# Mixing stage of a vision tower: work of two consecutive pairs interleaved in eleven steps, with the PSUM banks dealt anew

### What is the reference?

```python
zxbcdtdl = hidden_states @ in_proj_w.T + in_proj_b       # hidden_states: layernorm(h)
z, xBC = zxbcdtdl[..., :DIM], zxbcdtdl[..., DIM:DIM + CONV_DIM]
dt = zxbcdtdl[..., DIM + CONV_DIM:DIM + CONV_DIM + H]
dl = zxbcdtdl[..., DIM + CONV_DIM + H:].reshape(B, T, H, NL)
xp = jnp.pad(xBC, ((0, 0), (K - 1, 0), (0, 0)))
xBC = _silu(sum((xp[:, i:i + T, :] * conv_w[:, i] for i in range(K))))
x, Bm, Cm = ...                                          # parts of xBC
dt = _softplus(dt + dt_bias)
v = x * dt[..., None]
g = -jnp.exp(A_log)[None, None, :] * dt
lam = _softplus(L[None, None] * dl)
gc = jnp.cumsum(g, axis=1).transpose(0, 2, 1)
decay = jnp.exp(jnp.where(causal, gc[:, :, :, None] - gc[:, :, None, :], -jnp.inf))
lam_ts = jnp.take_along_axis(lam.transpose(0, 2, 1, 3), lvl[None, None], axis=3)
att = jnp.einsum('btgn,bsgn->bgts', Cm, Bm) * decay * lam_ts
y = jnp.einsum('bhts,bshp->bthp', att, v) + x * D[None, None, :, None]
yz = y.reshape(B, T, DIM) * _silu(z)
y = yz * jax.lax.rsqrt(jnp.mean(yz * yz, axis=-1, keepdims=True) + EPS) * norm_w
h = h + y @ out_proj_w.T + out_proj_b
```

### Which lines change?

Turn i now holds the heads and the output of pair i (`mixes`), the projections, convolution, decays and weights of pair i + 1 (`follows`), and the fetch and normalisation of pair i + 2 (`fetches`), in eleven steps on each engine. Turn -1 only prepares pair 0; the last turn only mixes pair 10. Two projections (an x tile and a z tile) share a bank, and two such banks alternate; transposed x and the decays share the single bank `ps_xT`, the head products have the single bank `ps_fm`. `att_block` has four buffers. The residual goes through `stream` in DRAM and comes back, and the level rows are stored by GpSimd's queue instead of SyncE's. The amounts of arithmetic stay.

```diff
--- before.py
+++ after.py
...
-        ps_turned = space.ps(stack, "mx_ps_turned", [128, 512])
-        ps_fm = [space.ps(stack, f"mx_ps_fm{b}", [128, 512]) for b in range(2)]
-        ps_decay = space.ps(stack, "mx_ps_decay", [128, 512])
+        ps_chan = [space.ps(stack, f"mx_ps_chan{b}", [128, 2, 256]) for b in range(2)]
+        ps_xT = space.ps(stack, "mx_ps_xT", [128, 512])
+        ps_fm = space.ps(stack, "mx_ps_fm", [128, 512])
+        ps_out = [space.ps(stack, f"mx_ps_out{h}", [128, 512]) for h in range(2)]
         ps_level = space.ps(stack, "mx_ps_level", [128, 512])
-        ps_decays = [ps_decay, ps_fm[0]]
-        ps_levels = [ps_level, ps_fm[1]]
-        ps_chan = ps_fm + [ps_decay, ps_level]
-        ps_dtl = space.ps(stack, "mx_ps_dtl", [128, 512])
-        ps_out = [space.ps(stack, f"mx_ps_out{h}", [128, 512]) for h in range(2)]
-        SS = KE * G2
+        ps_misc = space.ps(stack, "mx_ps_misc", [128, 512])
+        ps_levels = [ps_level, ps_misc]
+        QK = BOTH
...
+            def spread_first(i):
+                sp.wait_ge(att_ready, DC * (i + 1) + 2)
+                for g in range(BLOCKS):
+                    sp.wait_ge(y_ps_ready, GROUPS * i + g + 1)
...
+            def high(i, j, n, mixes):
+                p, side = (0, n) if n < 2 else (n - 1, 0)
+                act.wait_ge(fm_ready, FM_PAIRS * j + p + 1)
...
+                if n >= 2:
+                    m = n - 2
+                    if mixes:
+                        act.wait_ge(projected, GROUPS * i + m // 2 + 1)
+                        act.wait_ge(squares_ready, GROUPS * i + m // 2 + 1)
...
+            def smooth(j, n):
+                act.wait_ge(conv_done, CONV_TILES * j + n + 1)
...
+            def shrink(j, n):
+                cols = (CHUNKS[n][1] - CHUNKS[n][0]) * BOTH
+                act.wait_ge(decay_ps_ready, DC * j + n + 1)
+                if n >= 2:
+                    act.wait_ge(att_ready, DC * j + n + 1)
+                act.activation(decay[:, n % 2, 0:cols], ps_xT[0:R, 0:cols], ACT.Exp).then_inc(decay_ready, 1)
...
+            def turn(i, mixes, follows):
+                j = i + 1
+                for s in range(STEPS):
+                    if mixes and 2 <= s < GROUPS + 2:
+                        square(i, s - 2)
+                    if follows and s == 1:
+                        grow(j)
+                        log_grown(j)
+                        act.activation(table[:, :], one[0:1, :], ACT.Silu)
+                        high(i, j, 0, mixes)
+                        high(i, j, 1, mixes)
+                    if follows and s >= 3:
+                        smooth(j, 2 * s - 6)
+                        smooth(j, 2 * s - 5)
+                        high(i, j, 2 * s - 4, mixes)
+                        high(i, j, 2 * s - 3, mixes)
+                    if follows and s >= GROUPS:
+                        for n in CHUNKS_AT[s - GROUPS]:
+                            shrink(j, n)
+                if follows:
+                    smooth(j, CONV_TILES - 2)
+                    smooth(j, CONV_TILES - 1)
+                if mixes:
+                    act.wait_ge(sumsq_ready, i + 2)
...
+            def convolve(j, n, root):
+                for c in range(TAPS - 1):
+                    for k in range(n, n + 2):
+                        if c == 0:
+                            v.wait_ge(fm_read, FM_TILES * j + (k if k < 2 else 2 * k - 2) + 1 + 4)
...
+            def weigh(i, j, n, mixes):
+                if n == 0:
+                    v.wait_ge(qk_ready, j + 1)
+                a, b = CHUNKS[n]
+                now = decay[:, n % 2, 0:(b - a) * BOTH].rearrange("p (t h) -> p t h", h=HEADS)
+                v.wait_ge(decay_ready, DC * j + n + 3)
...
+            def attention(i, j, n, mixes):
+                a, b = CHUNKS[n]
+                cols = (b - a) * BOTH
+                v.wait_ge(weighed_ready, DC * j + n + 1)
+                v.wait_ge(level_ps_ready, DC * j + n + 1)
+                if n == 0 and mixes:
+                    for p in range(BLOCKS):
+                        v.wait_ge(block_ready[p], 16 * SPT * (GROUPS // BLOCKS) * (i + 1))
...
+            def values(i, g):
+                if g >= 2:
+                    v.wait_ge(y_ps_ready, GROUPS * i + g - 1 + BLOCKS)
+                if g == 0:
+                    v.wait_ge(dt_copied, i + 1)
+                v.wait_ge(xT_ready, GROUPS * i + g + 1)
+                v.tensor_tensor(vals[:, g % 2], ps_xT[0:R, :].rearrange("p (c h d) -> p c h d", c=2, h=GROUP),
...
+            def gate(i, k):
+                v.wait_ge(y_ps_ready, GROUPS * i + k + 1 + BLOCKS)
+                if k >= 2:
+                    v.wait_ge(squares_added, (GROUPS - 1) * i + k - 1)
...
+            def turn(i, mixes, follows, fetches):
+                j = i + 1
+                root = iter(())
+                if mixes:
+                    v.tensor_copy(dt_now[:, :, :], soft[:, :, 0:HEADS]).then_inc(dt_copied, 1)
+                if fetches:
+                    front(i + 2)
+                for s in range(STEPS):
+                    if mixes and s < GROUPS:
+                        values(i, s)
+                    if mixes and 3 <= s <= GROUPS + 1:
+                        add_squares(i, s - 2)
+                    if mixes and 1 <= s <= GROUPS:
+                        gate(i, s - 1)
+                    if follows:
+                        if s == 1:
+                            dtl_begin(j)
+                            convolve(j, 0, root)
+                        if s == 2:
+                            dtl_grown(j)
+                            dtl_soft(j)
+                            dtl_decay(j)
+                        if s == 3:
+                            dtl_levels(j)
+                        if s == 4:
+                            dtl_totals(j)
+                        if s == 5:
+                            query_keys(j)
+                        if s >= 3 and s < STEPS - 1:
+                            convolve(j, 2 * s - 4, root)
+                    if fetches:
+                        if s in (6, 7):
+                            front_shares(i + 2, [s - 6])
+                        if s == 7:
+                            v.wait_ge(moments_ready, 2 * (i + 2) + 2)
+                            root = front_root(i + 2)
+                    if follows and s == 9:
+                        weigh(i, j, 0, mixes)
+                        weigh(i, j, 1, mixes)
+                        attention(i, j, 0, mixes)
+                        attention(i, j, 1, mixes)
+                    if fetches and s == 9:
+                        assert next(root, True)
+                        front_normed(i + 2)
+                        front_biased(i + 2)
+                    if follows and s == 10:
+                        weigh(i, j, 2, mixes)
+                        attention(i, j, 2, mixes)
+                        weigh(i, j, 3, mixes)
+                        attention(i, j, 3, mixes)
+                        convolve(j, 2 * s - 4, root)
+                        weigh(i, j, 4, mixes)
+                        attention(i, j, 4, mixes)
+                if mixes:
+                    v.wait_ge(out_ready, i + 1)
+                    v.tensor_reduce(sumsq[:, :], ps_fm[0:R, 0:4].rearrange("p (h m) -> p h m", h=2), AX.X, ALU.add).then_inc(sumsq_ready, 1)
+                if fetches:
+                    front_turned(i + 2)
+                if mixes:
+                    v.wait_ge(rms_ready, i + 1)
...
+            def project(j, p, tiles):
+                pe.wait_ge(fm_read, FM_TILES * j + 2 * max(p, 1) + 2)
+                for side, tile in enumerate(tiles):
+                    out = ps_chan[p % 2][:, side, 0:G2]
...
             def turn_x(i, g):
                 if g == 0:
                     pe.wait_ge(decay_ready, DC * (i + 1) + 2)
-                    pe.wait_ge(xs_ready, CONV_TILES * (i + 1))
-                if g == 1:
-                    pe.wait_ge(att_ready, DC * (i + 1) + 2)
-                if g >= 2:
-                    pe.wait_ge(vals_ready, GROUPS * i + g - 1)
-                out = (ps_decay, ps_level)[g % 2]
+                else:
+                    pe.wait_ge(vals_ready, GROUPS * i + g)
+                pe.wait_ge(xs_ready, CONV_TILES * i + 4 + 2 * g)
...
             def heads(i, g):
                 pe.wait_ge(vals_ready, GROUPS * i + g + 1)
-                pe.wait_ge(block_ready[g % 2], 16 * SPT * (GROUPS // 2 * i + g // 2 + 1))
-                if g >= 2:
-                    pe.wait_ge(y_read, GROUPS * i + g)
+                pe.wait_ge(block_ready[g % BLOCKS], 16 * SPT * (GROUPS // BLOCKS * i + g // BLOCKS + 1))
+                pe.wait_ge(y_read, GROUPS * i + g + 1)
+                if g == 0:
+                    pe.wait_ge(sumsq_ready, i + 1)
...
             def project_out(i, g):
                 pe.wait_ge(yz_ready, GROUPS * i + g + 1)
+                if g == 0:
+                    pe.wait_ge(out_read, i + 1)
...
```

(215 more changed lines are left out.)

260 lines of the change are left out of this document (99 added, 161 removed).

### Where does the old version spend its time?

How to read it: one execution, slowest core, us unless ns; L and a number is a source line. 1 busy time by engine, 2 the same in 40 slices (tenths; PEclk the granted TensorE clock), 3 DMA queues, 4 the chain that set the end, 5 groups by cost and what they waited for, 6 DMA issues and landing times. The chain is left out here.

```text
span 2103.5 us, 37164 instructions
## 1 busy us (share of the span) xinstructions
PE 1662.6 (79%) x11554; PEld 1445.5 (69%) x11554; DVE 1342.7 (64%) x3618; ACT 779.5 (37%) x1993; POOL 436.2 (21%) x513
## 2 busy tenths in 40 slices
PE   5869710799997489889889889898897446999798
PEld 3548600799997467667678667676685346888798
DVE  4655522666664577688677777776775474676577
ACT  1223203454452436356255263463561221343211
POOL 1220145121120301012022021020200156222153
PEclk8888655899999679889979899898898568999999
DMA  5530036332221201112112012011110312333132
GB/s 185 232 125 1 0 114 215 109 126 88 83 91 47 51 19 39 39 31 44 34 32 49 25 35 50 22 40 38 32 31 26 109 31 77 123 105 111 61 85 61
DMA packets 136230, 148.26 MB, mean 70 GB/s; under 512 B 61498, under 2 KB 115966, under 8 KB 133770
## 3 DMA queue, kind: packets, MB, share of 16 engines
q1 hardware_dynamic: 102180, 72.71, 12.4%
q0 software_dynamic: 27360, 50.55, 8.2%
q10 hardware_dynamic: 6576, 23.78, 3.0%
HBM read 79.65 MB, written 55.02 MB: 64 GB/s over the span
## 5 line engine op out<-in xcount | busy, mean ns | idle before, releaser
L1696 DVE SCALAR_TENSOR_TENSOR mx_xs<-mx_padded,mx_taps,mx_xs 128x228 f32<-128x228 f32 x594 | 232.2, 448 | 10.4 <-ACT mx_xs L1552 8.2
L1157 PE MATMUL x_ps_up<-x_rowsT_hi,x_up_hi 128*128 128x256 f32 (+1 forms) x668 | 196.0, 293 | 36.1 <-DVE x_rowsT_lo L1076 12.9
L1872 PE MATMUL mx_ps_fm<-mx_att_block,mx_vals 114*64 114x114 f32 x1408 | 165.9, 390 | 51.3 <-DMA mx_att_block<-mx_att 50.2
L1157 PE MATMUL x_ps_up<-x_rowsT_lo,x_up_hi 128*128 128x256 f32 (+1 forms) x668 | 191.6, 287 | 0.0
L1157 PE MATMUL x_ps_up<-x_rowsT_hi,x_up_lo 128*128 128x256 f32 (+1 forms) x668 | 191.1, 286 | 0.0
L1881 PE MATMUL mx_ps_out<-w_out,mx_zs 128*114 128x256 f32 x704 | 178.4, 397 | 3.8 <-DVE mx_zs L1770 3.8
L1872 PEld LDWEIGHTS mx_ps_fm<-mx_att_block,mx_vals 114*64 114x64 f32 x1408 | 115.5, 160 | 86.6 <-DMA mx_att_block<-mx_att 43.7
L1571 ACT ACTIVATE mx_y<-mx_zs 128x456 f32<-128x456 f32 x88 | 51.4, 584 | 325.5 <-DVE mx_zs L1770 325.5
L1881 PEld LDWEIGHTS mx_ps_out<-w_out,mx_zs 128*114 128x114 f32 x704 | 120.8, 181 | 57.3 <-issue 27.7
L1157 PEld LDWEIGHTS x_ps_up<-x_rowsT_hi,x_up_hi 128*128 128x128 f32 (+1 forms) x668 | 127.7, 191 | 44.5 <-issue 28.3
L1492 POOL TENSOR_TENSOR mx_mark<-mx_mark 1x1 f32<-1x1 f32 x11 | 4.9, 442 | 727.9 <-DVE mx_index L1592 638.1
(11 more groups left out here) (317 smaller groups left out, 4903.9 us busy)
## 6 DMA issues: line engine op xcount, KB each, us to landing
x_rows<-slot_rows SPq DMA_DIRECT2D x52, 256.0 KB, 2.7
expert_rows<-x_result SPq DMA_DIRECT2D x48, 256.0 KB, 2.2
mx_att_block<-mx_att SPq DMA_DIRECT2D x264, 45.1 KB
slot_rows<-tk_zeros ACTq DMA_DIRECT2D x9, 1024.0 KB, 6.3
expert_rows<-tk_zeros ACTq DMA_DIRECT2D x9, 1024.0 KB, 9.7
x_up_raw<-in_w_in POOLq DMA_DIRECT2D x8, 1024.0 KB
x_down_raw<-in_w_out POOLq DMA_DIRECT2D x8, 1024.0 KB
tk_patches<-in_patches SPq DMA_DIRECT2D x22, 342.0 KB
```

Of the source, the lines that this page charges most:

```text
L1157: ins = pe.matmul(out, wt[p][:, u, k, m * 128:m * 128 + w], xt[:, k, :], start=(k == 0 and c == 0), stop=(k == KE - 1 and c == 2))
L1696: v.scalar_tensor_tensor(dst, padded[:, n % RING, :, c:c + SEQ], taps[:, n, c:c + 1], dst, ALU.mult, ALU.add).then_inc(conv_step if c < TA ...
L1872: ins = pe.matmul(ps_fm[g % 2][low * HD:(low + 1) * HD, m * G2 + h * R:m * G2 + (h + 1) * R], vals[:, g % 2, h, n, :], att_block[:, g % 2, ...
```

### What were the times without the change?

| | before |
|---|---|
| time, median of 3 runs | 2106.58 us (2099.7 to 2110.61) |
| the profiled execution's own time | 2105.28 us |
| its span | 2103.5 us |
| TensorE matmuls busy | 1662.6 us, 79% |
| VectorE busy | 1342.7 us, 64% |
| ScalarE busy | 779.5 us, 37% |
| GpSimd busy | 436.2 us, 21% |

### What was expected?

The prediction took TensorE to bound the mixing stage. Ten turns with some 17 us idle instead of 10 were to lose about 50 us, with filling and draining about even: 2155 us, range 2070 to 2215.

### What happened to the run time?

Run time went up by 6.5%.

The changed kernel takes 2243.41 us (2240.52 to 2248.28) against 2108.6 us of the kernel before: a ratio of 1.0648, 95% interval 1.0617 to 1.0678. The profiled execution has a span of 2239.0 us.

The account below looks back on a forecast made before the run.

Parts of the forecast that it names:

- Slower, because idle time rises: Full turns: TensorE idles some 17 us instead of 10, a turn takes about 87 to 89 us; chance of slower 0.69.
- The softplus chain: Steps 1 to 3: 16 us of serial VectorE and ScalarE work; TensorE has 5 us of work meanwhile, so 11 idle.
- The seam: Between two pairs: the dt projection waits for the result of the pair before, about 3 us.
- The decay chunks: Steps 8 to 10: these chunks wait behind the convolution, about 3 us.
- The slow clock: TensorE: short idle leaves a slow clock, as 0.57 around the wait ahead of the first heads shows; no time given.
- Filling and draining: Start and end of the interleaving: about 55 and 45 us, against one pair and part of the old front about even.
- The sum: Whole kernel: ten turns lose about 50 us, start and end are about even, giving 2155 us.
- The way to the other side: TensorE in the turns: work counted as serial overlaps, idle falls to 5 us a turn, about 2055 us; faster 0.25.

### Why was the prediction right in its cause and too low in its size?

The main cause of the outcome (2243.41 us, 6.5% slower) is where the softplus of the next pair's dt stands in the in-order lists. ScalarE runs it ahead of the first two evacuations, VectorE stops at their convolution, and TensorE's third step begins with the total (the running sums of the decays), which needs the softplus. With the two evacuations put ahead of the softplus and the total one step later, no work changed, the kernel took 2112.6 us, 0.5% slower than before; the turn fell from 95.6 to 83.7 us, where the kernel before has 83.3.

The prediction had this cause. The step that failed is its sum. It put 7 us more idle TensorE time into a turn (17 instead of 10), entered only 50 us of these 70 for ten turns, took TensorE's busy time as unchanged, and took filling and draining as even. Measured were 10.2 us more idle time a turn, 2.1 us more busy time, and 15.7 us more for filling and draining.

- **Slower, because idle time rises: right.** The prediction set about 17 us of idle TensorE time a turn against 10 before. The trace has 20.4 against 10.2. The old gaps did close: of the 102.5 us in ten turns, 45.7 were waits for the DMA of the attention weights and 20.3 for evacuations, and the longest waits of the changed kernel hold neither. The prediction's turn of 82.4 us with 72 us busy came from a window that leaves out the first 11 us of the first turn; whole turns take 83.3 us with 73.1 busy, and the idle time is the same.
- **The softplus chain of 16 us that idles TensorE for 11: right.** From the first softplus operation (1065.27) to the last result of the chain (1079.8) pass 14.5 us, and TensorE waits 7.15 + 2.99 = 10.1 us in them. The prediction counted three table loads in the chain, one too many: one of the three stands ahead of the chain (at 1054.84 us), run while ScalarE waited. Those in the chain measure 1.28 us each. This agrees with the 1283 ns that the Trainium skill gives in "ScalarE: Activation LUTs", section "What ACT_TABLE_LOAD costs". Nothing is added to it here: the operations on either side of a load are 1.31 us apart (1068.01 to 1069.32).
- **The seam, where one turn meets the next, about 3 us: too small.** TensorE waits 3.7 us for the result of the pair before, and 1.1 us for the last exponential.
- **The decay chunks (decays and attention weights, five chunks at the end of a turn), about 3 us: too small.** The third chunk's levels waited 5.0 us, because VectorE put the first two chunks behind a convolution whose tiles ScalarE evacuated late. With these chunks moved ahead of the convolution alone the kernel took 2170.28 us, and the turn was 6.9 us shorter: 4.3 us of waiting, and 2.6 us of slow matmuls behind it.
- **The slow clock: named, but given no time.** Busy time for the same matmuls is 751.4 us in ten turns instead of 730.7, so 2.1 us a turn. With the two waits of the softplus chain filled by useless matmuls the kernel took 2230.64 us instead of 2243.41, the granted clock behind the waits was 1.00 instead of 0.50, and the projections there started 0.11 us apart instead of 0.21. So idling there costs 1.8 us a turn beyond the idle time itself, as a mean; the matmuls directly behind the waits are 1.5 of it (from the total to the next heads pass 1.7 us instead of 3.2). The Trainium skill, "TensorE: Matmul & The Clock Gate", Part 1, gives the clock gate two states, 1.2 and 2.4 GHz, which the two granted clocks and the two spacings agree with.
- **Filling and draining (about 55 and 45 us) even with one old turn and part of the front: the sizes right, the comparison wrong.** They took 57.5 + 38.3 = 95.8 us. The last turn of the kernel before, which they replace, took 80.1, and the front ahead of it did not get shorter (37.3 us before from the stage's first load to its first large projections, 39.3 after). From these projections to the last result the stage is longer by 138 us (1051.3 after 913.2), the ten turns alone by 122.5, so 15.7 us are left for this term.
- **The sum.** In ten turns 72.4 us were missing: 31.7 of idle time, 20.7 of busy time, and 20 because 50 us were entered for ten turns where 17 instead of 10 gives 70. With the 15.7 us of filling and draining these are the 88 us by which 2155 was too low. How the upper end of the range, 2215 us, was reached, the prediction does not say.
- **The way to the other side, idle of 5 us a turn and 2055 us: not what this change does, but what its structure can do.** With the chain and the chunks moved, and the dt projection no longer held by the result of the pair before, idle was 5.6 us a turn and the kernel took 2026.52 us, 3.5% faster than before. The order inside the steps, with that one wait, decides the sign.

What no term of the prediction has is the growth of ScalarE's table loads: 108 in the stage after 44, ten a turn instead of four, as the exponentials of the chunks now stand between other functions. ScalarE's busy time in ten turns rises from 398.3 to 488.2 us. One load of 1.28 us lies in the chain that the seam waits for, and two stand ahead of the late evacuation that held the chunks (at 1122.15 and 1126.18 us). No run took them out, so what they cost is not shown.

What stays open: how the last 8.4 us a turn, from 83.7 to 75.3, divide between the decay chunks and the seam. The traces divide the idle part, 6.0 us: the wait for the third chunk's levels, 5.0 us a turn, is gone, a new wait for the decay bank takes 0.7, and the wait at the dt projection fell from 3.9 to 1.5. The other 2.4 us are busy time, at a granted clock of 0.96 instead of 0.91, and stay undivided. Moved alone in the changed kernel, the chunks gave 6.9 us; the release of the dt projection was not run by itself.

### What carries over to other kernels?

When two iterations are interleaved on in-order engines, follow each engine's list through one turn and ask what stands behind every long dependent chain: an evacuation placed behind a softplus stopped two other engines, and putting it ahead was worth 6.8 us of 95.6. Put the consumer of such a chain as late as its result is needed (5.1 us more). Price an idle gap on TensorE as the gap plus the matmuls behind it at half speed, and take that price from a row of the same kernel behind a gap. Before you compare turns, check that both windows hold the same number of matmuls.

### What was not expected of the hardware?

Filling only the first part of a wait gave nothing: 40 matmuls in it left waits of 2.69 and 2.99 us, and behind them the granted clock was still 0.50, with the turn again at 95.56 us. Only when both waits were down to 0.69 and 0.32 us did that clock go to 1.00, the spacing of the projections from 0.21 to 0.11 us, and the turn to 93.8.
